# Sheaf layer of a four-layer graph network: row mask and bias moved to TensorE, squares and products taken per 16 columns from PSUM, reflection factors and norms held in PSUM

## The diff under test

The lower-triangle mask of the equality matrix is no longer multiplied in by VectorE: one bf16 matmul over 512 columns adds a large number to the masked places of the source row in PSUM before the comparison, and the count is taken straight from the comparison's result. The bias b2 is added by a one-partition fp32 matmul over 512 columns into the bank of the vectors. VectorE copies each bank of vectors out, and squares and multiplies its 16 columns from PSUM at once, with their two reductions. The reflection factors and the two norm vectors are written to a PSUM bank and read from there as operands.

```diff
 def scatter_pe(self, pe, o, k):
             for j in range(n):
-                last = pe.matmul(o.row_ps[q % 2][:, j * P:(j + 1) * P], bcast(o.SRC[:, 4 * q + j:4 * q + j + 1], [P, P]),
-                                 self.ident[:], start=True, stop=True)
+                pe.matmul(o.row_ps[q % 2][:, j * P:(j + 1) * P], bcast(o.SRC[:, 4 * q + j:4 * q + j + 1], [P, P]),
+                          self.ident[:], start=j == 0, stop=False, skip_group_check=True)
+            last = pe.matmul(o.row_ps[q % 2][:, 0:n * P], o.IB[:], o.UP[:, 0:n, :].rearrange("p a b -> p (a b)"),
+                             start=False, stop=True, skip_group_check=True)
...
 def scatter_dve(self, v, w, o, k, b):
-                w(v.tensor_tensor(o.EL[:, 0:n, :], o.EQ[q % 2][:, 0:n, :], bcast(self.lower[:].unsqueeze(1), [P, n, P]), ALU.mult))
-                w(v.tensor_reduce(o.CNT[:, 4 * q:4 * q + n], o.EL[:, 0:n, :], AX.X, ALU.add))
+                v.tensor_reduce(o.CNT[:, 4 * q:4 * q + n], o.EQ[q % 2][:, 0:n, :], AX.X, ALU.add).then_inc(o.s_cnt, 1)
...
-            w(v.tensor_scalar(o.CNT[:], o.CNT[:], 0.5, None, ALU.is_gt))
+            v.wait_ge(o.s_cnt, k * o.groups + o.groups)
+            w(v.tensor_scalar(o.CNT[:], o.CNT[:], 1.5, None, ALU.is_gt))
...
 layer 1, TensorE
                                     last = pe.matmul(vp[q % 2][:, (4 * i + j) * 32:(4 * i + j + 1) * 32], R[j % 2][:, i * P:(i + 1) * P],
-                                                     W2b[:], start=True, stop=True)
+                                                     W2b[:], start=i == 0 and j == 0, stop=False, skip_group_check=True)
+                                if j == 3:
+                                    last = pe.matmul(vp[q % 2][:], ones[:], bcast(b2[0:1, :].unsqueeze(1), [1, 16, 2 * D]),
+                                                     start=False, stop=True, skip_group_check=True)
...
 layer 1, VectorE
                         for q in range(SG):
                             v.wait_ge(s_vm, k * (4 * SG) + 4 * (q + 1))
-                            v.tensor_tensor(V[:, 16 * q:16 * q + 16, :], vp[q % 2][:].rearrange("p (a f) -> p a f", f=2 * D),
-                                            bcast(b2[:].unsqueeze(1), [P, 16, 2 * D]), ALU.add).then_inc(s_vc, 1)
+                            VQ = vp[q % 2][:].rearrange("p (a f) -> p a f", f=2 * D)
+                            a, n = 16 * q, min(16, CH - 16 * q)
+                            w(v.tensor_copy(V[:, a:a + 16, :], VQ))
+                            v.tensor_tensor(S[1][:], VQ, XY[:, a:a + 16, :], ALU.mult)
+                            w(v.tensor_tensor(S[0][:], VQ, V[:, a:a + 16, :], ALU.mult))
+                            v.sem_inc(s_vc, 1)
+                            v.tensor_reduce(n2[:, a:a + n, :], pair(S[0][:, 0:n, :]), AX.X, ALU.add)
+                            w(v.tensor_reduce(tt[:, a:a + n, :], pair(S[1][:, 0:n, :]), AX.X, ALU.add))
...
-                        w(v.tensor_tensor(Q[:], VV, VV, ALU.mult))
-                        w(v.tensor_reduce(n2[:], pair(Q[:]), AX.X, ALU.add))
+                        TT, DP, NP_ = vp[0][:, 0:2 * CH].rearrange("p (c a) -> p c a", a=2), vp[0][:, 2 * CH:3 * CH], vp[0][:, 3 * CH:4 * CH]
+                        v.tensor_copy(DP, DD[b][:])
+                        v.tensor_copy(NP_, SN[:])
...
-                        w(v.tensor_tensor(Q[:], VV, XX, ALU.mult))
-                        w(v.tensor_reduce(tt[:], pair(Q[:]), AX.X, ALU.add))
-                        w(v.scalar_tensor_tensor(tt[:], tt[:], -2.0, n2[:], ALU.mult, ALU.mult))
-                        w(v.tensor_tensor(pair(Q[:]), pair(VV), spread(tt[:]), ALU.mult))
+                        w(v.scalar_tensor_tensor(TT, tt[:], -2.0, n2[:], ALU.mult, ALU.mult))
+                        w(v.tensor_tensor(pair(Q[:]), pair(VV), spread(TT), ALU.mult))
...
-                        w(v.scalar_tensor_tensor(tt[:], tt[:], -2.0, n2[:], ALU.mult, ALU.mult))
-                        w(v.tensor_tensor(pair(Q[:]), pair(VV), spread(tt[:]), ALU.mult))
+                        w(v.scalar_tensor_tensor(TT, tt[:], -2.0, n2[:], ALU.mult, ALU.mult))
+                        w(v.tensor_tensor(pair(Q[:]), pair(VV), spread(TT), ALU.mult))
...
-                        w(v.tensor_tensor(o.VAL[:], Q[:, :, 0:D], bcast(DD[b][:].unsqueeze(2), [P, CH, D]), ALU.mult))
+                        w(v.tensor_tensor(o.VAL[:], Q[:, :, 0:D], bcast(DP.unsqueeze(2), [P, CH, D]), ALU.mult))
...
-                        w(v.tensor_tensor(Q[:, :, D:2 * D], Q[:, :, D:2 * D], bcast(SN[:].unsqueeze(2), [P, CH, D]), ALU.mult))
+                        w(v.tensor_tensor(Q[:, :, D:2 * D], Q[:, :, D:2 * D], bcast(NP_.unsqueeze(2), [P, CH, D]), ALU.mult))
```

More of the change, by code:

```diff
@@ L144, in setup @@
         self.tail = sb("last_rows", [P, HID])
+        self.same_pair = sb("not_later", [P, P])
         self.starts3 = self.dram("starts3", (E + NP, 3))
@@ L957, in scatter_buffers @@
         if find_first:
-            o.EL = sb("equal_earlier", [P, 4, P])
+            o.UP = sb("upper_mask", [P, 4, P], BF16)
+            o.IB = sb("ident_bf", [P, P], BF16)
+            o.s_up, o.s_cnt = sem("masks_ready"), sem("earlier_counted")
             o.CNT = sb("earlier", [P, CH])
@@ L967, in scatter_buffers, with masks @@
         return o
+    def masks(self, v, w, o):
+        v.tensor_copy(o.IB[:], self.ident[:])
+        w(v.tensor_tensor(self.same_pair[:], self.lower[:], self.ident[:], ALU.add))
+        v.tensor_scalar(o.UP[:], bcast(self.same_pair[:].unsqueeze(1), [P, 4, P]), 1.0, -65536.0, ALU.subtract, ALU.mult).then_inc(o.s_up, 1)
     def scatter_pe(self, pe, o, k):
@@ L1210, in sheaf_edges @@
             o.s_src = s_xy
+            ones = sb("ones", [1, P])
+            S = [sb(f"squares{i}", [P, 16, 2 * D]) for i in range(2)]
+            s_one = sem("ones_ready")
             srcv = self.t["src"].rearrange("(p c) -> p c", p=P)
@@ L1243, in _ @@
                 def _(pe):
+                    pe.wait_ge(o.s_up, 1)
+                    pe.wait_ge(s_one, 1)
                     def products(k, b):
@@ L1298, in _ @@
                     w0 = Chain(v, s_v)
+                    self.masks(v, w0, o)
+                    v.memset(ones[:], 1.0).then_inc(s_one, 1)
                     v.memset(XY[:], 0.0)
@@ L1325, in compute @@
                         v.sem_inc(s_used, 1)
+                        pair = lambda ap: ap.rearrange("p c (a f) -> p c a f", a=2)
                         for q in range(SG):
                             v.wait_ge(s_vm, k * (4 * SG) + 4 * (q + 1))
-                            v.tensor_tensor(V[:, 16 * q:16 * q + 16, :], vp[q % 2][:].rearrange("p (a f) -> p a f", f=2 * D),
-                                            bcast(b2[:].unsqueeze(1), [P, 16, 2 * D]), ALU.add).then_inc(s_vc, 1)
-                        v.wait_ge(s_vc, k * SG + SG)
@@ L1332, in compute @@
-                        pair = lambda ap: ap.rearrange("p c (a f) -> p c a f", a=2)
+                            VQ = vp[q % 2][:].rearrange("p (a f) -> p a f", f=2 * D)
[4 more added lines that the diff above has]
+                            v.sem_inc(s_vc, 1)
```

## The computation

```python
xs, xd = (x[src], x[dst])
def reflection(a, b):
    h = relu(concatenate([a, b], axis=1) @ W1.T + b1)      # 64 hidden units
    return h @ W2.T + b2                                   # 16 values
def householder(v):
    vn = v / maximum(norm(v, axis=1, keepdims=True), 1e-12)
    return eye(d)[None] - 2.0 * vn[:, :, None] * vn[:, None, :]
F_s = householder(reflection(xs, xd))
F_d = householder(reflection(xd, xs))
L_sd = -einsum('eki,ekj->eij', F_s, F_d)
coef = deg_inv_sqrt[src] * deg_inv_sqrt[dst]
msg_s = coef[:, None] * einsum('eij,ej->ei', L_sd, xd)
msg_d = coef[:, None] * einsum('eji,ej->ei', L_sd, xs)
out = x - zeros_like(x).at[src].add(msg_s) - zeros_like(x).at[dst].add(msg_d)
return relu(out)
```

## Where the time went without the edit

| | |
|---|---|
| time, median of 3 runs | 33548.32 us (33490.42 to 33572.7) |
| profiled execution | 33583.06 us, span 33581.3 us |
| GpSimd busy over the span | 23930.9 us (71%) |
| VectorE / TensorE / ScalarE busy | 9113.8 (27%) / 8584.6 (26%) / 1931.4 us (6%) |
| gathers of the sheaf layer | 3125, first start 11021.3 us, last 21081.6 us |
| scatter-add, all 6250 in the span | shortest 1553, median 1554, longest 5655 ns |

### Profiler output for the unedited kernel

The page is one execution under the profiler, slowest core; times in us unless marked ns, Lnnn a source line. Parts: engine busy times, 40 slices in busy tenths (PEclk is TensorE's granted clock), DMA queues, the critical chain, the costliest instruction groups (busy, mean ns, idle before and its releaser), DMA issues. The chain is left out here.

```text
span 33581.3 us, 173335 instructions
## 1 busy us (share of the span) xinstructions
PE 8584.6 (26%) x50463; PEld 7491.0 (22%) x50463; DVE 9113.8 (27%) x14323; ACT 1931.4 (6%) x4835; POOL 23930.9 (71%) x20072
## 2 busy tenths in 40 slices
PE   0000000000000244444444444434443434200003
PEld 0000000000000143333333333334443433100003
DVE  1333334111111133333333333322121211333332
ACT  0000000000000000000000000011111111000000
POOL 5656554677776577778778777868888884576775
PEclk9999999655555555555555555566676766655556
DMA  2111111011111011111111111222222221466664
GB/s 68 25 25 25 24 25 28 18 26 26 24 26 22 8 13 11 11 11 8 12 12 8 11 11 11 10 35 11 13 11 13 13 9 24 153 187 184 186 187 132
DMA packets 2304455, 1388.97 MB, mean 41 GB/s; under 512 B 1186461, under 2 KB 2150386, under 8 KB 2286402
## 3 DMA queue, kind: packets, MB, share of 16 engines
q0 software_dynamic: 1385008, 606.86, 15.2%
q10 hardware_dynamic: 814800, 576.02, 5.4%
q1 hardware_dynamic: 103746, 195.36, 1.7%
HBM read 666.59 MB, written 710.23 MB: 41 GB/s over the span
## 5 line engine op out<-in xcount | busy, mean ns | idle before, releaser
L1049 POOL DMA_INDIRECT acc<-column_sums,sum_rows x6250 | 10340.3, 1654 | 2400.4 <-issue 1917.1
L663 POOL DMA_INDIRECT gathered<-gat_table,src_index x6250 | 6359.5, 1018 | 3043.9 <-issue 2063.2
L1811 POOL DMA_INDIRECT gathered<-message_table,src_index x3125 | 3106.3, 994 | 1319.2 <-issue 1154.1
L1234 POOL DMA_INDIRECT gathered<-sheaf_table,src_index x3125 | 2994.0, 958 | 1028.3 <-issue 1027.4
L511 PE MATMUL transposed<-ident,last_rows 128*128 128x128 f32 (+3 forms) x5 | 2.2, 441 | 9212.2 <-DVE sums L543 9212.2
L990 PE MATMUL column_sum<-edge_values,equal_src 128*128 128x16 f32 x6250 | 1366.8, 359 | 3008.0 <-DVE equal_src L1003 1451.1
L990 PEld LDWEIGHTS column_sum<-edge_values,equal_src 128*128 128x128 f32 x6250 | 1423.6, 332 | 3030.5 <-issue 1572.5
L511 PEld LDWEIGHTS transposed<-ident,last_rows 128*128 128x128 f32 (+3 forms) x5 | 0.7, 148 | 9213.7 <-DVE sums L543 9213.7
L1831 DVE SCALAR_TENSOR_TENSOR gathered<-gathered,same 128x256 f32<-128x256 f32 x3000 | 1458.8, 486 | 1843.5 <-issue 1281.3
L764 PE MATMUL histogram<-high_onehot,low_onehot 128*128 128x98 bf16 x3125 | 368.6, 279 | 4910.9 <-DVE high_onehot L692 3180.5
L974 PE MATMUL src_row<-ident,src_chunk 128*128 128x128 f32 x6250 | 1559.5, 429 | 0.0
(11 more groups left out here) (339 smaller groups left out, 16442.4 us busy)
## 6 DMA issues: line engine op xcount, KB each, us to landing
message_rows<-gathered ACTq DMA_DIRECT2D x250, 1600.0 KB
gathered<-gat_table,src_index POOLq DMA_INDIRECT x6250
acc<-column_sums,sum_rows POOLq DMA_INDIRECT x6250
gat_rows<-scanned ACTq DMA_DIRECT2D x25, 3375.0 KB
gat_rows<-scanned ACTq DMA_DIRECT2D x25, 2125.0 KB
start_values<-starts SPq DMA_DIRECT2D x50, 1062.5 KB
gathered<-sheaf_table,src_index POOLq DMA_INDIRECT x3125
gathered<-message_table,src_index POOLq DMA_INDIRECT x3125
```

Of the source, the lines that this page charges most:

```text
L663: g.indirect_dma_start(G[b][:, j, :], None, tab, bass.IndirectOffsetOnAxis(ap=IX[b][:, j:j + 1], axis=0)).then_inc(s_g[b], 16)
L1049: g.indirect_dma_start(self.acc[s * PER_SET + i], bass.IndirectOffsetOnAxis(ap=o.IXS[b][:, j:j + 1], axis=0), o.SV[b][:, j, :], None, comp ...
L1234: g.indirect_dma_start(G[b][:, j, :], None, self.tab17, bass.IndirectOffsetOnAxis(ap=IX[b][:, j:j + 1], axis=0)).then_inc(s_g[b], 16)
L1811: g.indirect_dma_start(G[b][:, j, :], None, self.qtab, bass.IndirectOffsetOnAxis(ap=IX[b][:, j:j + 1], axis=0)).then_inc(s_g[b], 16)
```

## On the chip

Change in run time: +0.71%.

The changed kernel takes 33730.48 us (median of 10 runs, 33639.12 to 33793.85) beside 33492.54 us of the kernel before (median of 10, 33428.5 to 33572.7): ratio 1.0071, 95% interval [1.0058, 1.0084], so slower by 238 us, or 9.5 us for each of the 25 chunks.

A forecast was written before the change was run, and what follows sets the result against it. GpSimd and the compute chain were taken to bind each other: GpSimd 17 us a chunk shorter, chain 5 to 10 us longer, most freed time becoming waiting. A 2 us gain over 25 chunks, 50 us, gave 33,500 us, range 33,150 to 33,780.

The forecast's parts named there:

- two loops bind each other: Sheaf layer: GpSimd's 160 us gathers and 264 us scatter-adds a chunk, and the compute chain of products, tail and sums.
- the way back of the gain: GpSimd's waits for the compute chain: most of the 17 us a chunk freed on GpSimd turns into waiting.
- a group of sums during gathers: Sums in the compute chain: a group takes 32 us instead of 3.4 while GpSimd's gathers run.
- 17 us a chunk of relief for GpSimd: GpSimd's scatter-adds: about 17 us a chunk less, as four long SBUF operations vanish or get a PSUM operand.
- The tail: Tail of the compute chain: loses four operations of 4.3 us, last group gains about 3.5 us, so minus 14 us.
- The mask matmuls in the sums: TensorE in the sums: 32 mask matmuls at 0.43 us each, plus 14 us.
- The bias matmuls: TensorE: eight bias matmuls a chunk at 0.86 us each, adding 7 us.
- the chain, undisturbed by gathers: Compute chain of products, tail and sums: 5 to 10 us longer a chunk.
- gain of 50 us: Whole kernel: 2 us a chunk faster over 25 chunks; faster by over 0.3% was given chance 0.36.
- The time named for the other side: Rival: chain alone sets the period, every chunk grows 7 us, 33,720 us; slower by over 0.3% had chance 0.30.

## Looking back

### Why the prediction was wrong

The main cause: the bias matmul, which uses a single row of TensorE's array, brought TensorE's clock down in the products phase and made the products of each chunk about 30 us longer instead of the 7 us that were forecast. With that matmul alone added to the old kernel the time rose to 1.0138 of the old; with it alone taken out of the changed kernel (and the bias omitted) the time was 0.994; with the same sum made by a matmul over all 128 rows it was 0.9972, where the changed kernel is at 1.0071 [1.0058, 1.0084]. With 128 rows the clock rose once in the products and held to their end in each of the 15 chunks that had them free of gathers; with one row it fell back three to six times in each of 24.

Point by point:

- That two loops bind each other (GpSimd's stream of gathers and scatter-adds, and the compute chain of products, tail and sums) was right. So was the way back of the gain: GpSimd's waits for column sums rose from 8.7 to 37 us a chunk and ate the 17 us it had been given. The forecast put a group of sums during gathers at 32 us; in full gather phases it takes 45 to 48. Leaving the first chunk aside, GpSimd waited for them between gathers and scatter-adds eight times of 22 before (12 to 31 us) and every time after (27 to 47 us).
- The 17 us a chunk of relief for GpSimd was right: the mean scatter-add fell from 1733 to 1600 ns, times 125.
- The tail: forecast minus 14 us. From the last group of vectors to the edge values it took 50.0 us before (13130.6 to 13180.6 us) and 35.5 after (13159.2 to 13194.7 us).
- The mask matmuls in the sums: forecast plus 14 us. A group went from 3.41 to 3.84 us, 32 of them are plus 14 us, and the sums from first to last went from 102 to 115 us where no gathers fell into them. The size was right, the price partly by luck: the 0.43 us were the mean of one trace record (428 ns), and each of the fp32 matmuls priced leaves two. With the mask back on VectorE the time was 1.0039.
- The bias matmuls: forecast eight times 0.86 us, plus 7 us. This term was mis-sized and is where the prediction failed. The products took 74 to 91 us before (mean 85) and 108 to 126 us after (mean 117), where no gathers fell into them; the granted clock fell from between 0.76 and 0.96 to between 0.58 and 0.69. The forecast priced an added instruction by its duration and held the clock of all others fixed. When only the row count was changed to 128, the clock was 0.95 to 0.96 in ten of 15 such chunks, and the matmul cost 0.90 us a group, 7 us a chunk. That this is just the forecast price is luck: 0.86 us was the mean of one trace record (905.6 us over 1216 records), but these were 608 matmuls with two records each, so 1.49 us each at the clock they had.
- So the chain, undisturbed by gathers, grew by roughly 30 us (-14 tail, +14 mask, +32 bias) and not by 7; the short steps between the phases gave some 4 us back. From one opening copy to the next it took 259 us before in three of four chunks without any gather (244 us in the fourth, at a clock of 0.96), and 289 us after in the one such chunk.
- Only 9.5 us a chunk reached the total. The traces show where most of the rest went, though no run was aimed at it. With products of average length an undisturbed chunk is an estimated 260 us before and 285 us after (those 259 and 289 us, with products of 85 and 117 us put in); the actual chunks took 424 and 432 us, so the gathers of a chunk, 160 and 159 us, added 164 us before and 147 after. After, they fall entirely into the sums, of which about four groups still get through. Before, in 15 of 25 chunks gathers fell into the products, which in the worst of these took 259 to 273 us with 138 to 159 us of gathers in them, so 109 to 125 us outside the gathers instead of 85. In the changed kernel that happened in the first chunk only.
- The forecast of a gain of 50 us turned into a loss of 238 us. The time named for the other side, 33,720 us, was close to the measured 33,730, but for a chain that is only 7 us longer and passes all of it on: the measured chain is some 30 us longer and passes on a third. The near number is luck.

The Trainium skill, TensorE: Matmul & The Clock Gate, "Part 1: The HAM clock gate", describes the lower level of 1.2 GHz as the default, and activity as what releases the throttle. The measurements show that occupying the engine is not enough: with the one-row bias matmul moved into the only gap of each group, TensorE was busy for 119.00 of 119.00 us at a granted clock of 0.57, and with the 128-row one at the group's end it was busy for 73.93 of 80.00 us at 0.97. In the sums of the old kernel TensorE was busy for 40.00 of 40.00 us (13210 to 13250 us) at 0.50. Where the page, read as "busy means fast", and these runs differ, the runs decide. What brought the clock up late in four of the 15 chunks with 128 rows (105 to 128 us instead of 81) is open.

That the sums straddle every gather phase is seen in the traces (261 us from the first to the last sum instead of 102). Why a hand-over between engines takes some 20 us while GpSimd issues gathers, and far less while it issues scatter-adds, is open; no run was aimed at it.

### What to carry to other kernels

Before moving a bias or a mask into a TensorE stream, check how many rows of the array the added matmul uses: an fp32 matmul on one partition can slow every matmul around it, and replicating its operands over 128 partitions with a constant of 1/128 cost only its own 0.90 us a group in most chunks here. Price a change on TensorE with the granted clock of its phase, not with durations alone, and count how many trace records one matmul leaves before taking a row's mean as its price. And where two engines' loops bind each other, time freed on the one that waits less is paid back as waiting, unless the other gets shorter too.

### What the runs showed of the hardware that was not expected

- A one-row fp32 matmul over 512 columns in each group (2.07 us of one that took 17.6 us) took the granted clock of the products to 0.58 to 0.69, from 0.76 to 0.96 without it. The same matmul on 128 rows gave 0.95 to 0.96 in ten of 15 chunks, which without a bias matmul was reached in one of 13; in four it was 0.56 to 0.71. In bf16 the one-row matmul gave 0.78 to 0.86.
- With the 128-row matmul the clock never fell within the products once it had risen (15 chunks). With the bias matmul left out and all else the same it fell four to seven times in 12 of 13 chunks, so the full-array matmul added work and steadied the clock.
- During gathers, a hand-over between compute engines took some 20 us (a group of sums took 45 to 48 us instead of 3.84), while the 1.55 us scatter-adds beside the same work did not slow it.
- One 4.32 us VectorE multiply stretched a scatter-add to 5.15 us with both operands in SBUF and left it at 1.57 us with one of them in PSUM.
